# A six-layer local-attention block: sine product read from PSUM, norm guard folded into the norm product, state shifted in PSUM, and a new order of the steps

**Profile.** The page is one execution under the profiler, slowest core; times in us unless marked ns, Lnnn a source line. Parts: engine busy times, 40 slices in busy tenths (PEclk is TensorE's granted clock), DMA queues, the critical chain, the costliest instruction groups (busy, mean ns, idle before and its releaser), DMA issues.

```text
span 360.4 us, 11439 instructions; the slowest of 8 cores (348.8 to 360.4 us)
## 1 busy us (share of the span) xinstructions
PE 307.6 (85%) x4691; PEld 247.8 (69%) x4691; DVE 259.8 (72%) x519; ACT 237.2 (66%) x470; POOL 207.2 (57%) x188
## 2 busy tenths in 40 slices
PE   8799799989479899898698889888968989988785
PEld 7676699878346677676476767666747677767664
DVE  1263512266868989898667989999865898989943
ACT  2201555532646797978659799886947879777834
POOL 1293014200988678787845878886756878828300
PEclk9896999998857999999879999999989999999999
DMA  5699910060140357215637147814447142361500
GB/s 148 138 261 303 235 54 2 1 175 2 58 104 2 114 146 201 60 60 118 177 103 178 61 120 206 212 41 137 109 138 201 50 128 53 109 172 60 120 2 15
DMA packets 37648, 41.20 MB, mean 114 GB/s; under 512 B 14857, under 2 KB 24798, under 8 KB 36830
## 3 DMA queue, kind: packets, MB, share of 16 engines
q1 hardware_dynamic: 37594, 40.49, 41.2%
q10 hardware_dynamic: 4, 0.00, 0.0%
HBM read 34.06 MB, written 6.42 MB: 112 GB/s over the span
## 4 chain that ended last, share of the span: by engine, by line
PE 46%; DVE 33%; issue 10%; ACT 8%; POOL 1%; DMA 1%; SPq 0%; DVEq 0%; ACTq 0%; POOLq 0%
DVE t L1340 7%; PE bank L763 6%; DVE rt L1355 4%; PE bank L740 4%; DVE rn L1347 3%; PE bank L788 3%; DVE sm L1371 3%; PE bank L664 3%; ACT raw L977 2%; PE pair L564 2%; PE bank L668 2%; PE bank L665 2%; PE bank L575 2%; DVE hn L1407 2%; PE pair L575 2%
## 5 line engine op out<-in xcount | busy, mean ns | idle before, releaser
L1550 POOL TENSOR_TENSOR rt<-rt,t 128x512 f32<-128x512 f32 x48 | 69.3, 1453 | 27.8 <-DVE t L1340 27.1
L1544 POOL TENSOR_TENSOR rt<-raw,rot 128x512 f32<-128x512 f32 x48 | 76.2, 1595 | 10.7 <-ACT raw L977 10.6
L1521 POOL TENSOR_TENSOR w_lo<-w_raw,w_hi 128x512 fp32r<-128x512 f32 x36 | 46.4, 1302 | 55.6 <-ACT w_hi L892 55.6
L1355 DVE TENSOR_TENSOR rt<-rt,rn 128x512 f32<-128x512 f32 x48 | 43.7, 910 | 2.0 <-POOL rt L1550 1.2
L1340 DVE TENSOR_TENSOR t<-raw,rot 128x512 f32<-128x512 f32 x48 | 40.9, 852 | 3.0 <-ACT raw L977 1.9
L684 PE MATMUL bank<-const,rt 128*128 128x128 f32 x192 | 31.1, 287 | 8.5 <-DVE rt L1355 8.4
L664 PE MATMUL bank<-w_hi,x_parts 128*128 128x512 f32 x72 | 34.9, 484 | 1.2 <-DVE x_parts L1177 0.8
L977 ACT ACTIVATE raw<-bank 128x512 f32<-128x512 f32 x48 | 28.4, 594 | 11.2 <-PE bank L668 11.0
L731 PEld LDWEIGHTS pair<-v,pT 64*32 64x32 f32 x1536 | 17.2, 106 | 21.1 <-issue 12.7
L731 PE MATMUL pair<-v,pT 64*32 64x64 f32 x1536 | 21.7, 225 | 11.0 <-issue 6.2
L684 PEld LDWEIGHTS bank<-const,rt 128*128 128x128 f32 x192 | 23.0, 147 | 11.2 <-issue 11.1
(11 more groups left out here) (222 smaller groups left out, 685.4 us busy)
## 6 DMA issues: line engine op xcount, KB each, us to landing
v<-v_rows SPq DMA_DIRECT2D x36, 256.0 KB, 4.5
w_raw<-in_L_ffn_Wqkv_dram SPq DMA_DIRECT2D x6, 1024.0 KB, 5.4
v_rows<-vn SPq DMA_DIRECT2D x24, 256.0 KB, 2.1
w_raw<-in_L_ffn_Wqkv_dram SPq DMA_DIRECT2D x12, 256.0 KB, 7.1
wo<-in_L_ffn_Wo_dram SPq DMA_DIRECT2D x6, 512.0 KB
v<-v_rows SPq DMA_DIRECT2D x12, 192.0 KB, 3.0
w_in<-in_L_ffn_W_in_dram SPq DMA_DIRECT2D x2, 1024.0 KB, 12.3
w<-in_L_ffn_W_dram SPq DMA_DIRECT2D x6, 341.0 KB
```

The lines of the kernel that those rows point to most:

```text
L1355: dve.tensor_tensor(x, x, k.rn_r[c][:, n * per:(n + 1) * per].unsqueeze(2).to_broadcast([P, per, DH]), ALU.mult).then_inc(s["nrm"], 1)
L1521: pool.tensor_tensor(k.w_lo[l % 2][:, i, :], k.w_raw[:, i, :], k.w_hi[l % 2][:, i, :], ALU.subtract)\
L1544: pool.tensor_tensor(heads(k.rt[:, chunk(n)]), heads(k.raw[:, chunk(n)]), cosv, ALU.mult)\
L1550: pool.tensor_tensor(k.rt[:, chunk(n)], k.rt[:, chunk(n)], k.t2[:, chunk(n)], ALU.add)\
```

**Timings so far.**

| | before |
|---|---|
| median of 3 runs | 362.72 us (358.71 to 364.83) |
| the profiled execution | 361.77 us |
| its span on the slowest core | 360.4 us |
| spans of the eight cores | 348.8 to 360.4 us |
| TensorE, busy | 307.6 us (85%) |
| VectorE, busy | 259.8 us (72%) |
| ScalarE, busy | 237.2 us (66%) |
| GpSimd, busy | 207.2 us (57%) |
| chain that ended last | TensorE 46%, VectorE 33%, issue 10%, ScalarE 8% |
| copy of the projection to `raw` (ScalarE, 48 times) | 594 ns each |
| softmax subtraction from PSUM (VectorE, 128x512) | 692 ns each |
| state scaling from PSUM (VectorE, 128x128) | 351 ns each |

**Reference program.**

```python
def attn_layer(x, Wqkv, qs, ksc, Wo):
    q, k, v = jnp.split(x @ Wqkv, 3, -1)          # then split into heads
    q = l2norm(q) * qs                            # t / max(norm(t), 1e-12)
    k = l2norm(k) * ksc
    q = q * cos * scale + rotate_half(q) * sin * scale
    k = k * cos * inv + rotate_half(k) * sin * inv
    return local_attention(q, k, v) @ Wo          # windows of 32

def ffn_layer(x, g, bln, W1, b1, W2, b2):
    xn = (x - mu) / jnp.sqrt(var + 1e-05) * g + bln
    a, gate = jnp.split(xn @ W1 + b1, 2, -1)
    return a * gelu(gate) @ W2 + b2

for i in range(6):
    x = attn_layer(shift_tokens(x), ...) + x
    x = ffn_layer(shift_tokens(x), ...) + x
```

**Patch.** The sine product reads the projection where TensorE left it in PSUM, no longer from ScalarE's copy; the bank is released by the sine product. The guard against a zero norm is no longer an instruction of its own: a tiny bias goes into the logarithm, and the norm product becomes one instruction that takes the smaller of the reciprocal norm and 1e12 and multiplies. The layer-norm state is scaled in place in its PSUM bank and shifted from there. The slots of all engines are new, with one table for each chunk, and some steps of a unit stand in a new order.

```diff
 PE:   project(n)
-            bank = one_bank_for(("qk", j), "raw", j + 1)
+            bank = one_bank_for(("qk", j), "rot_sin", j + 1)
 ACT:  raw(n)
                 act.wait_ge(s["rot_cos"], QK_CHUNKS * (v - 1) + n + 1)
-                act.wait_ge(s["rot_sin"], QK_CHUNKS * (v - 1) + n + 1)
 ACT:  norm(h), which waits for sq_sum instead of ss, as the next square(h) does
-            settle(act.activation(rn, rn, ACT.Ln))
+            settle(act.activation(rn, rn, ACT.Ln, bias=k.tiny[:, :]))
 DVE:  rotate(n), whose wait for raw stays
-            dve.tensor_tensor(pairs(k.t2[:, chunk(n)]), pairs(k.raw[:, chunk(n)])[:, :, ::-1, :], sinv,
+            raw = k.one.at["qk", QK_CHUNKS * v + n]
+            dve.tensor_tensor(pairs(k.t2[:, chunk(n)]), pairs(raw)[:, :, ::-1, :], sinv,
                               ALU.mult).then_inc(s["rot_sin"], 1)
 DVE:  norms(h)
             dve.tensor_reduce(rn, heads(k.sq_r[h][:, :]), AX.X, ALU.add).then_inc(s["sq_sum"], 1)
-            dve.wait_ge(s["sq_sum"], 2 * v + h + 1)
-            dve.tensor_scalar(rn, rn, 1e-24, None, ALU.max).then_inc(s["ss"], 1)
 DVE:  normalise(n)
-            dve.tensor_tensor(x, x, k.rn_r[c][:, n * per:(n + 1) * per].unsqueeze(2).to_broadcast([P, per, DH]),
-                              ALU.mult).then_inc(s["nrm"], 1)
+            rn = k.rn_r[c][:, n * per:(n + 1) * per].unsqueeze(2).to_broadcast([P, per, DH])
+            dve.scalar_tensor_tensor(out=x, in0=rn, scalar=MOST, in1=x, op0=ALU.min, op1=ALU.mult)\
+                .then_inc(s["nrm"], 1)
 DVE:  normalise_state()
-            settle(dve.scalar_tensor_tensor(out=xn, in0=k.one.at["xc", v][:, 0:P], scalar=k.col("ln_g", l), in1=xn,
+            state = k.one.at["xc", v][:, 0:P]
+            settle(dve.scalar_tensor_tensor(out=state, in0=state, scalar=k.col("ln_g", l), in1=xn,
                                             op0=ALU.mult, op1=ALU.mult))
-            dve.tensor_scalar(k.hn[c][:, :], xn, k.col("ln_b", l), None, ALU.add).then_inc(s["hn"], 1)
+            dve.tensor_scalar(k.hn[c][:, :], state, k.col("ln_b", l), None, ALU.add).then_inc(s["hn"], 1)
```

The order, by VectorE's table (the other engines' tables change in the same way; `v0` and `norm0` come earlier on ScalarE, `v0` earlier on TensorE):

```diff
-DVE_AT = dict(sin0=41, sin1=50, ss0=54, nrm0=74, ss1=70, sin2=75, nrm1=75, sin3=87, nrm2=88, nrm3=102,
-              smax0=104, smax1=118, ssum0=130, ssum1=140, att0=144, att1=155, z_mid=173, hn=183, hh0=192,
-              hh1=192, hh2=196, z_out=197)
+DVE_AT = (dict(sin0=36, sin1=38, ss0=38, sin2=42, sin3=57, nrm0=66, ss1=77, nrm1=85, nrm2=97, nrm3=103, smax0=112,
+               smax1=125, ssum0=128, ssum1=133, att0=142, att1=160, z_mid=171, hn=175, hh0=182, hh1=188, hh2=188,
+               z_out=194),
+          dict(sin0=44, sin1=47, ss0=51, sin2=68, sin3=76, nrm0=81, ss1=82, nrm1=84, nrm2=87, nrm3=95, smax0=95,
+               smax1=108, ssum0=113, ssum1=124, att0=127, att1=133, z_mid=176, hn=186, hh0=200, hh1=201, hh2=205,
+               z_out=211))
```

More of the change, by code:

```diff
@@ L46 @@
 LN_EPS = 1e-5
+TINY = 1e-37
+MOST = 1e12
 NEG = -1.0e30
@@ L175 @@
 LATE_SPACING = 86
[L176 to L181, removed]
@@ L182 @@
-DVE_AT = dict(sin0=41, sin1=50, ss0=54, nrm0=74, ss1=70, sin2=75, nrm1=75, sin3=87, nrm2=88, nrm3=102,
-              smax0=104, smax1=118, ssum0=130, ssum1=140, att0=144, att1=155, z_mid=173, hn=183, hh0=192,
-              hh1=192, hh2=196, z_out=197)
-POOL_AT = dict(cos0=40, cos1=47, add0=50, cos2=76, cos3=79, add1=60, add2=78, add3=84, lo0=87, lo1=95, lo2=102)
-SP_AT = dict(st0=15, st1=25, pair0=25, pair1=77, w_proj=98, w_rest=264, out=426)
+PE_AT = (dict(qk0=0, qk1=0, v0=18, qk2=24, qk3=30, v1=33, tqk0=51, tqk1=52, tqk2=55, s0=61, tqk3=69, s1=81, tp0=89,
+              a0=105, tp1=107, a1=122, to0=122, to1=133, wo0=133, wo1=134, xc=137, var=140, up0=147, up1=150, up2=155,
+              down0=156, down1=156, down2=156, out=227),
+         dict(qk0=0, qk1=3, v0=18, qk2=31, qk3=31, v1=39, tqk0=48, tqk1=48, tqk2=59, s0=59, tqk3=67, s1=73, tp0=76,
+              a0=97, tp1=108, a1=117, to0=119, to1=130, wo0=130, wo1=130, xc=139, var=141, up0=148, up1=150, up2=156,
+              down0=158, down1=166, down2=166, out=271))
@@ new lines @@
+ACT_AT = (dict(raw0=6, raw1=14, sq0=14, v0=15, raw2=16, raw3=17, norm0=18, sq1=22, v1=25, norm1=27, hi0=29, tqk0=33,
+               tqk1=39, tqk2=56, hi1=61, tqk3=71, exp0=72, hi2=81, tp0=87, exp1=89, tp1=90, o0=101, o1=101, lnsq=114,
+               rstd=128, table=144, gelu0=145, gelu1=148, gelu2=163, out=214),
+          dict(raw0=0, raw1=3, sq0=3, v0=9, raw2=10, raw3=11, norm0=12, sq1=13, v1=22, norm1=25, hi0=26, tqk0=26,
+               tqk1=36, tqk2=47, hi1=51, tqk3=71, exp0=82, hi2=83, tp0=85, exp1=95, tp1=102, o0=109, o1=111, lnsq=121,
+               rstd=130, table=141, gelu0=152, gelu1=152, gelu2=158, out=275))
@@ L189 @@
+POOL_AT = (dict(cos0=0, cos1=0, add0=0, add1=0, cos2=0, add2=0, cos3=46, add3=49, lo0=50, lo1=77, lo2=82),
+           dict(cos0=0, cos1=0, add0=0, add1=0, cos2=0, add2=0, cos3=0, add3=0, lo0=36, lo1=55, lo2=61))
+SP_AT = (dict(st0=3, st1=5, pair0=18, pair1=40, w_proj=76, w_rest=108, out=190),
+         dict(st0=0, st1=9, pair0=35, pair1=61, w_proj=76, w_rest=95, out=135))
 SIGNALS = (
@@ L196 @@
     "pe_spT spT pe_at1 x3 "
-    "zpad zero_kv w_hi w_lo x_hi x_lo pe_qk raw sq sq_sum ss norm rot_cos rot_sin rot_add nrm pe_qkT qkT pe_v vn "
+    "zpad zero_kv w_hi w_lo x_hi x_lo pe_qk raw sq sq_sum norm rot_cos rot_sin rot_add nrm pe_qkT qkT pe_v vn "
     "pe_s smax exp pe_pT pT pe_o att pe_oT oT pe_wo z_mid ln_xc ln_sq ln_var ln_sd hn pe_w1 gelu hh pe_w2 z_out "
@@ L231, in __init__ @@
         self.eps_ln = sb("eps_ln", [P, 1])
+        self.tiny = sb("tiny", [P, 1])
         self.eps0 = sb("eps0", [P, 1])
@@ L653, in unit @@
         halves = slice(0, DH), slice(DH, P)
-        t = Slots(PE_AT)
+        t = Slots(PE_AT[c])
         def product(bank, i, first=False):
@@ L804, in unit @@
         project(1)
+        yield from t.to("v0")
+        values(0)
         yield from t.to("qk2")
@@ L808, in unit @@
         project(3)
-        yield from t.to("v0")
-        values(0)
         yield from t.to("v1")
@@ L816, in unit @@
         transpose_qk(1)
+        yield from t.to("tqk2")
+        transpose_qk(2)
         yield from t.to("s0")
         scores(0)
-        yield from t.to("tqk2")
-        transpose_qk(2)
         yield from t.to("tqk3")
@@ L982, in square @@
             if v:
-                act.wait_ge(s["ss"], 2 * (v - 1) + h + 1)
+                act.wait_ge(s["sq_sum"], 2 * (v - 1) + h + 1)
             act.activation(k.sq_r[h][:, :], k.raw[:, half(h)], ACT.Square).then_inc(s["sq"], 1)
@@ L987, in norm @@
             rn = k.rn_r[c][:, h * HEADS:(h + 1) * HEADS]
-            act.wait_ge(s["ss"], 2 * v + h + 1)
+            act.wait_ge(s["sq_sum"], 2 * v + h + 1)
             exp_ln()
-            settle(act.activation(rn, rn, ACT.Ln))
+            settle(act.activation(rn, rn, ACT.Ln, bias=k.tiny[:, :]))
             act.activation(rn, rn, ACT.Exp, scale=-0.5).then_inc(s["norm"], 1)
@@ L1063, in evacuate_out @@
             act.activation(k.o_rows[:, c, :], k.one.at["out", c][:, 0:P], ACT.Copy).then_inc(s["out_rows"], 1)
-        t = Slots(ACT_AT)
+        t = Slots(ACT_AT[c])
         yield from t.to("raw0")
@@ L1071, in unit @@
         square(0)
+        yield from t.to("v0")
+        evacuate_v(0)
         yield from t.to("raw2")
@@ L1075, in unit @@
         raw(3)
+        yield from t.to("norm0")
+        norm(0)
         yield from t.to("sq1")
         square(1)
[L1078 to L1081, removed]
         yield from t.to("v1")
@@ L1085, in unit @@
         norm(1)
+        yield from t.to("hi0")
+        high(0)
         yield from t.to("tqk0")
@@ L1091, in unit @@
         evacuate_qk(2)
-        yield from t.to("hi0")
-        high(0)
         yield from t.to("hi1")
@@ L1097, in unit @@
         evacuate_qk(3)
+        yield from t.to("exp0")
+        exp(0)
         yield from t.to("hi2")
         high(2)
-        yield from t.to("exp0")
-        exp(0)
         yield from t.to("tp0")
@@ L1429, in add_feed_forward @@
                                          op0=ALU.mult, op1=ALU.add).then_inc(s["final"], 1)
-        t = Slots(DVE_AT)
+        t = Slots(DVE_AT[c])
         yield from t.to("sin0")
@@ L1437, in unit @@
         norms(0)
+        yield from t.to("sin2")
+        rotate(2)
+        yield from t.to("sin3")
+        rotate(3)
+        yield from t.to("nrm0")
+        normalise(0)
         yield from t.to("ss1")
         norms(1)
[L1440 to L1443, removed]
         yield from t.to("nrm1")
         normalise(1)
-        yield from t.to("sin3")
-        rotate(3)
         yield from t.to("nrm2")
@@ L1486, in pool_program @@
     pool.memset(k.ones_d[:, :], 1.0 / D)
+    pool.memset(k.tiny[:, :], TINY)
     pool.memset(k.eps_ln[:, :], LN_EPS).then_inc(s["ones"], 1)
@@ L1555, in low @@
                 split_low(l + 1, NCHUNK // TC * c + j)
-        t = Slots(POOL_AT)
+        t = Slots(POOL_AT[c])
         yield from t.to("cos0")
```

(2 more changed lines are left out.)

**Outcome.** New time over old: 0.9694, so faster.

The kernel after takes 350.27 us (median of 4 runs, 349.02 to 352.00), the kernel before 362.71 us beside it (358.71 to 364.83). The ratio is 0.9694, with a 95% interval of 0.9637 to 0.9750: 3.1% faster, 12.4 us. In the profiled executions the slowest core's span went from 360.4 to 350.7 us, and the mean over the eight cores from 356.8 to 341.8 us.

The account below looks back on a forecast made before the run. VectorE was taken to set the units' pace; removing 1.9 us leaves it 16.9, under TensorE's 17.8. Units 1.4 us shorter over eleven intervals give 15 to 16 us: 362.7 less 16, about 347 us, range 335 to 360.

Parts of the forecast that it names:

- Products of two SBUF tiles are held until GpSimd's instruction ends: VectorE's products in each unit: waiting inside them behind GpSimd's running instruction; one norm product lasted 1.75 us, other copies 0.69.
- Four norm products, 0.87 us, if the three-operand form isn't held: VectorE, per unit: four norm products each lose 0.22 us of hold, 0.87 us together, provided the three-operand form escapes it.
- Sine product from PSUM, 0.43 us: VectorE, per unit: four sine products reading the projection from PSUM each save 0.11 us, 0.43 us together.
- shift from PSUM, 0.34 us: VectorE, per unit: the 128x128 shift, read from PSUM, falls from 693 ns to the state scaling's 351, saving 0.34 us.
- The guard, 0.23 us: VectorE, per unit: removing the guard instruction saves 0.23 us.
- ScalarE's copy of the projection leaves the way to the sine product: Between projection and sine product: the copy to raw, about 0.6 us, no longer stands in the way.
- VectorE sets the pace, and TensorE's 17.8 us is the next bound: Repeated units: VectorE, busy 18.73 of 20.00 us, sets the pace; cut to 16.9, it falls under TensorE's 17.8, capping the gain.
- Units of 18.6 us, 1.4 less, eleven times: Repeated units: each about 18.6 us, 1.4 less, over eleven intervals 15 to 16 us in all.
- TensorE may wait for banks held until the sine product, and the new order may add waits of its own: Counter-case in each unit: one further 2 us wait would end near 368 us; chance of slower 0.08.

**Why the forecast time was right and part of its reason wrong.**

The forecast was 347 us, from 335 to 360; the time is 350.27 us, down from 362.71.

**The main cause.** The change is worth 12.4 us only as a whole. It joins a new order of the steps with operations that keep VectorE out of GpSimd's way. A "hold" is time inside a VectorE instruction in which it can't go on until GpSimd's running instruction ends; a "unit" is the median time from the start of one of the twelve repeated units to the next. The new order alone, with the old operations, has more holds and took 404.37 us. The folded guard and the shift from PSUM alone, in the old order, changed nothing (ratio 0.9998). The new order without only the PSUM operand of the sine product took 381.15 us, and without only the folded guard and the PSUM shift 376.60 us. The sine product from PSUM can't be had in the old order, whose waits then form a circle. All together take 350.27 us, and a unit went from 20.00 to 19.12 us.

That the new operations are what makes the new order usable is shown. Why its unit is then shorter than the old one is shown only in part. In the old order, VectorE's holds were not all: with GpSimd's instructions cut to 64 of 512 columns a unit still took 19.88 us, and only when two casts of the next layer's weights were also moved out of ScalarE's way to the gelu did it take 19.27 us. (Moved alone, with GpSimd's instructions at full length, they brought new holds and cost 7.5%.) The new order has one of these casts less there. But in the new order with the old operations and short GpSimd instructions, which has one cast less as well, a unit took 19.73 us, although VectorE was busy 16.7 us in it, no longer than the 16.9 us in the kernel after. So the last 0.6 us come from the new operations, and not by shorter holds; which of them brings it, and how, stays open.

**"Products of two SBUF tiles are held until GpSimd's instruction ends": right, and larger than read.** The same new order with the old operations fell from 404.37 to 362.36 us when GpSimd's instructions were cut to an eighth of their columns from the second layer on, while VectorE's norm product fell from 1228 to 767 ns and its sine product from 1243 to 737. The Trainium skill, page "SBUF — State Buffer", section "Who interferes with whom", states that a VectorE instruction with two SBUF inputs contends with a GpSimd instruction that reads SBUF, and that the one which issues second blocks until the first is done. The trace agrees: a norm product ended 0.54 us behind the end of GpSimd's instruction before the change, and 0.55 us behind it after. Two instructions that read one SBUF tile, the shift and the guard, were held as well.

**"Four norm products, 0.87 us, if the three-operand form isn't held": wrong.** It is held. The mean went from 907 ns on one core to 859 ns on another, 0.2 us a unit. The operands decide, not the form: both still come from SBUF.

**"Sine product from PSUM, 0.43 us" and "shift from PSUM, 0.34 us": right.** They went from 797 to 687 ns and from 693 to 351 ns. But the forecast priced them at the holds of the old order. In the new order the sine product's operand alone is worth about 31 us: read from SBUF, it took 1152 ns, and the kernel 381.15 us.

**"The guard, 0.23 us": half.** There are two in a unit, 0.47 us together in the old order. Put back into the new order together with the shift from SBUF, it took 615 ns each time.

**"ScalarE's copy of the projection leaves the way to the sine product": wrong.** The change keeps VectorE's wait for the copy, and 6.0 us of VectorE's idle time on one core still end with it.

**"VectorE sets the pace, and TensorE's 17.8 us is the next bound": only partly so.** VectorE's busy time came out as forecast, 16.9 us a unit, but by luck, since errors made up for each other. On average of the undisturbed units (those near the median) of all cores the norm products gave 0.27 us instead of 0.87, the guards 0.47 instead of 0.23, the shift 0.44 instead of 0.34, and the sine products 0.41 for 0.43; that is 1.6 of the measured 1.8 us, and the rest isn't placed. Nor did VectorE's holds set the pace by themselves: with them almost gone and nothing else of the order changed, the old order's unit was still 19.88 us, and it fell to 19.27 us only with two of ScalarE's casts moved as well. Units near TensorE's 17.8 us were never seen.

**"Units of 18.6 us, 1.4 less, eleven times": too large a step, with gains that were left out.** The unit lost 0.88 us. The mean span over the cores still fell by 15.0 us: 7.9 from nine shorter units, 2.9 from long units that became less long, 1.9 in the first interval, and 2.3 at the two ends. That the sum came near the time is luck: its errors went both ways.

**"TensorE may wait for banks held until the sine product, and the new order may add waits of its own": the first didn't happen, the second did where the old operations stayed.** In the kernel after, none of TensorE's waits ends with a sine product. The new order with the old operations cost 4.0 us a unit, and it came with holds: VectorE's instructions took 3.1 us more a unit.

What stays open: which of the other moves in the new order are worth something, and why the new order with short GpSimd instructions and the old operations still needs 19.73 us a unit where the kernel after needs 19.12. The guard stands in the way of the norm there, but it was not taken out alone.

**What to carry to other kernels.**

In this kernel the price of a VectorE instruction that works in SBUF was not its own: a norm product took 0.68 us or 1.76, by what was left of GpSimd's instruction, so a mean from one order says little for another. Look for such instructions first (one that is longer than its shortest copy and ends just behind GpSimd's), give one operand a place in PSUM where it already lies there, and only then order the steps; an order laid for one set of operations was 12% slower with another. And before you put a gain down to the busiest engine, look for the queue that is right behind it: here, taking the holds out of VectorE's queue in the old order gained 0.1 us.

**What the runs showed of the hardware that was not expected.**

A hold can cost more than the instruction: the guard on 128x16 numbers took 1.24 us, until 0.04 us behind GpSimd's additions, where 0.17 us was seen without a hold. The hold goes both ways: in the kernel before, 387 of the 840 GpSimd instructions of 128x512 from the third unit on took over 1.45 us, and each of these ended 1.12 to 1.16 us behind the end of a VectorE instruction of the held kinds; in the kernel after there were 266. VectorE's reductions weren't held: the sum of squares, which reads one SBUF tile, took 1206 to 1215 ns in every run on average, with GpSimd's instructions long or short. The sine product with one operand in PSUM took 684 to 687 ns in the new order, while the norm products beside it took 859 and 1074 ns. Moving two casts on ScalarE, whose copies of the projection took 594 ns with and without the move, made the kernel 7.5% slower, since the GpSimd instructions that follow the casts met other instructions on VectorE, which then took 3.0 us more a unit.
